# A selective-scan layer: the stretch ahead of the first scan rewritten

## The diff under test

The two filling passes are replaced by a `first()` on each engine. The first sequence has tiles of its own, laid into the scan's buffers `H` and `dA`, and semaphores of its own; the second sequence's feed-forward layer and norms run between. Norms of the first sequence use VectorE's `bn_stats` and `bn_aggr` with a square root on ScalarE; part of the second sequence's norm is on GpSimd. The four x projections go to four banks, and the products with `u` are issued tile by tile. `DT` and `UT` of the first sequence are written on chip, and the first two blocks of `Bd` are built by VectorE. GpSimd does the counter increments, and further ones for what is skipped. Blanks of region 0 are stored by ScalarE's queue in `first()`, those of region 1 by SyncE's in the first scanning pass.

```diff
-    def steps(engine, step, ready=()):
-        step(-2, False, False, False, True)
-        for s, n in ready:
-            engine.wait_ge(s, n)
-        step(-1, False, False, True, True)
+    def steps(step):
         step(0, True, False, True, True)
...
+    bank = [pUB[:, m // 2, m % 2 * T:(m % 2 + 1) * T] for m in range(KI)]
...
+    def blank(engine, region, i):
+        lo = (i * GS + 1) * EL
+        engine.dma_start(dram["diag"][region:region + 1, lo:lo + GS * EL].rearrange(...), X2[...]).then_inc(d_blank, 16)
...
 # SyncE, in step
+                    if b == 0 and n % 3 and n < 3 * FILLS // 2:
+                        blank(sp, 1, n - 1 - n // 3)
...
 # ScalarE
+            def first():
+                act.wait_ge(p_var, 1)
+                nc.scalar.activation(sd0, mv[:, :, 1], ACT.Sqrt, bias=EPS).then_inc(p_sd, 1)
...
+                act.wait_ge(zero, at(1))
+                for i in range(FILLS // 2):
+                    blank(nc.scalar, 0, i)
+                act.wait_ge(x_in, at(32))
+                mean_of(nc, act, ln1, root1, X, junk, norm1[0], 1)
+                squares_of(nc, act, ln1, X, junk, norm1[0], norm1[1], 1)
+                root_of(nc, act, ln1, root1, norm1[1], norm1[2], 1)
+                for i in range(FILLS // 2, FILLS):
+                    blank(nc.scalar, 0, i)
+                for i in range(2):
+                    act.wait_ge(t1, at(2 + i + 1))
+                    nc.scalar.activation(XNT[:, :, i * PAIR * P:(i + 1) * PAIR * P], pA[:, :, :], ACT.Copy, bias=1.0).then_inc(t1_out, 1)
+                for seq in (2, 3):
+                    act.wait_ge(p_var, seq)
+                    nc.scalar.activation(sd0, mv[:, :, 1], ACT.Sqrt, bias=EPS).then_inc(p_sd, 1)
...
+                for what, m in (("tap", 0), ("tap", 1), ("u", 0), ("tap", 2), ("u", 1), ("tap", 3), ("u", 2), ("u", 3)):
...
+                for pair in range(2):
...
+                for m in range(KI):
+                    act.wait_ge(p_z, m + 1)
+                    nc.scalar.activation(zo0[m], bank[(m + 2) % KI], ACT.Silu).then_inc(z_done, 1)
...
 # VectorE
+            def moments(x, js):
+                for j in js:
+                    last = nc.vector.bn_stats(stats[:, j, :], x[:, j, :])
+                settle(last)
...
+            def step_size(m):
+                dve.wait_ge(p_soft, m + 1)
+                settle(nc.vector.tensor_tensor(w0[:, m, :], taps0[:, m, :], e0[:, m, :], ALU.subtract))
+                nc.vector.tensor_tensor(DT[:, m, :], w0[:, m, :], relu0[:, m, :], ALU.add).then_inc(du_in[m], 16)
+                dve.wait_ge(du_in[m], at(16))
+                nc.vector.tensor_tensor(w0[:, m, :], DT[:, m, :], U[:, m, :], ALU.mult).then_inc(p_du[m], 1)
...
 # GpSimd
+            for s in counters:
+                pool.sem_inc(s, START)
+            for s, n in skipped:
+                pool.sem_inc(s, n)
...
+                step_size(1)
+                step_size(3)
...
 # TensorE
-            for s in counters:
-                pe.sem_inc(s, START)
...
+                for m in range(KI):
+                    project_first(bank[m], 0, m, p_xs)
+                for k in range(KI):
+                    pe.wait_ge(u_done, at(k + 1))
+                    mix(k, pP[:, :], c["bc_w"], 0, mm_bc)
+                    mix(k, bank[0], c["dt_w"], 0, p_dt)
+                    if k:
+                        mix(k - 1, bank[1], c["dt_w"], P, p_dt)
...
+                pe.wait_ge(z_done, at(KI))
+                force(0, 0, 0)
+                force(0, 0, 1)
```

More of the change, by code:

```diff
@@ L253, in step @@
                         sp.dma_start(X[:, :, :], tokens_of("x", a)).then_inc(x_in, 16)
-                    if scan and n % 2 == 0 and seq < 2 * NBLK - 1:
+                    if scan and n % 2 == 0 and seq < 2 * NBLK - 1 and (b or n):
                         load_block(b, seq + 1, GN * b + n)
-                    if scan and n in when["load 2"]:
+                    if scan and b and n in when["load 2"]:
                         load_du(b, 2 + when["load 2"].index(n))
@@ L287, in step @@
                         load_block(q, 0, GN * q - 2)
-            sp.dma_start(X[:, :, :], tokens_of("x", 0)).then_inc(x_in, 16)
+            sp.dma_start(x0, tokens_of("x", 0)).then_inc(p_x, 16)
             constants()
-            sp.wait_ge(zero, at(1))
-            steps(sp, step)
+            first()
+            steps(step)
             sp.wait_ge(o_st, at(16 * NB))
@@ L364, in step @@
                         last.then_inc(decay, 1)
+                    if b == 0 and n == 0:
+                        for m in (2, 3):
+                            act.wait_ge(p_tu, m + 1)
+                            nc.scalar.activation(UT[:, m, :], Y[m - 2][:, :], ACT.Copy).then_inc(du_in[m], 16)
                     if proj and n in when["keep u"]:
@@ L567, in _ @@
[L567 to L585, removed]
+            def settle(ins):
+                links[0] += 1
+                ins.then_inc(p_link, 1)
+                dve.wait_ge(p_link, links[0])
+            def moments(x, js):
+                for j in js:
+                    last = nc.vector.bn_stats(stats[:, j, :], x[:, j, :])
+                settle(last)
@@ new lines, in collect, with whiten @@
+            def collect(done):
+                for j in range(NJ):
+                    last = nc.vector.bn_aggr(mv[:, j, :], stats[:, j, :])
+                last.then_inc(done, 1)
+            def whiten(out, x, sd, ready, done, count):
+                dve.wait_ge(ready, count)
+                settle(nc.vector.reciprocal(rs0, sd))
+                for j in range(NJ):
+                    last = nc.vector.tensor_scalar(out[:, j, :], x[:, j, :], mv[:, j, 0:1], rs0[:, j:j + 1], ALU.subtract, ALU.mult)
+                last.then_inc(done, 1)
@@ new lines, in convolve_first @@
+            def convolve_first(m):
+                for i in range(1, DC):
+                    j = DC - 1 - i
+                    if i == 1:
+                        dve.wait_ge(p_tap, m + 1)
+                    else:
+                        dve.wait_ge(p_conv, (DC - 1) * m + i - 1)
+                    nc.vector.scalar_tensor_tensor(out=taps0[:, m, i:], in0=bank[m][:, 0:T - i], scalar=c["conv_w"][:, m, j:j + 1],
+                                                   in1=taps0[:, m, i:], op0=ALU.mult, op1=ALU.add).then_inc(p_conv, 1)
@@ new lines, in relu_first, with build @@
+            def relu_first(m):
+                dve.wait_ge(p_abs, m + 1)
+                nc.vector.tensor_scalar(relu0[:, m, :], bank[m] if m < 2 else Y[m - 2][:, :], c["dt_b"][:, m:m + 1], 0.0,
+                                        ALU.add, ALU.max).then_inc(p_relu, 1)
+            def build(seq):
+                for i in range(2):
+                    nc.vector.tensor_tensor(Bd[:, seq, i, :].rearrange("p (j t s) -> p j t s", j=NJ, s=2),
+                                            mask.unsqueeze(1).unsqueeze(3).to_broadcast([P, NJ, HP, 2]),
+                                            BT[:, :, 4 * seq + 2 * i:4 * seq + 2 * i + 2].unsqueeze(2).to_broadcast([P, NJ, HP, 2]),
+                                            ALU.mult).then_inc(d_in[seq], 8)
@@ new lines, in give_h, with give_ut @@
+            def give_h(i):
+                dve.wait_ge(t2, at(2 + i + 1))
+                for k in range(KM):
+                    last = nc.vector.tensor_scalar(hT[:, k, i * PAIR * P:(i + 1) * PAIR * P], pA[:, k, :], c["norm_w"][:, k:k + 1],
+                                                   c["norm_b"][:, k:k + 1], ALU.mult, ALU.add)
+                last.then_inc(h_out, 1)
+            def give_ut(m):
+                dve.wait_ge(p_tu, m + 1)
+                nc.vector.tensor_copy(UT[:, m, :], pP[:, :]).then_inc(du_in[m], 16)
@@ new lines, in first @@
+            def first():
+                nc.vector.memset(X2[:, :, :], 0.0).then_inc(zero, 1)
+                nc.vector.memset(one[:, :], 1.0).then_inc(k_one, 1)
+                dve.wait_ge(p_x, 16)
+                moments(x0, range(NJ))
+                collect(p_var)
+                whiten(xn0, x0, sd0, p_sd, p_n1, 1)
+                dve.wait_ge(k_abs, 1)
+                link(nc.vector.reduce_max(mx[:, :], wabs[:, :, :].rearrange("p k f -> p (k f)"), AX.X))
+                dve.wait_ge(k_row, 1)
+                link(nc.vector.reduce_max(mx1[:, :], pm[0:1, 0:P], AX.X))
+                dve.wait_ge(k_col, 1)
+                link(nc.vector.tensor_scalar(sc[:, 0:1], pm[:, P:P + 1], 1.0 / QMAX, None, ALU.mult))
+                link(nc.vector.reciprocal(sc[:, 1:2], sc[:, 0:1]))
+                link(nc.vector.tensor_scalar(sc[:, 2:3], sc[:, 0:1], 0.5, None, ALU.mult))
+                link(nc.vector.tensor_scalar(wq[:, :, :], wk[:, :, :], sc[:, 1:2], ROUND, ALU.mult, ALU.add))
+                link(nc.vector.tensor_scalar(wabs[:, :, :], wq[:, :, :], ROUND, QMAX, ALU.subtract, ALU.min))
+                link(nc.vector.tensor_scalar(wq[:, :, :], wabs[:, :, :], -8.0, sc[:, 2:3], ALU.max, ALU.mult))
```

(190 more changed lines are left out.)

127 lines of the change are left out of this document (98 added, 29 removed).

## The computation

```python
x = x + 0.5 * ffn(layernorm(x))          # int4-rounded kernel, bias, low-rank part
x = x + attn(layernorm(x))
x = x + 0.5 * ffn(layernorm(x))

# attn(x), 512 channels, 64 states
h = layernorm(x) * norm_w + norm_b
x_ssm, z = split(h @ Win)
x_ssm = silu(causal_conv4(x_ssm) + conv_b)
dt = softplus(x_ssm @ dt_w + dt_b)
B, C = x_ssm @ Bp, x_ssm @ Cp
state_t = state_(t-1) * exp(dt_t * A) + (dt_t * x_t) * B_t     # A = -exp(A_log)
y_t = sum over states of state_t * C_t
out = x + ((y + x_ssm * D) * silu(z)) @ Wout
```

## Where the time went without the edit

| what | us |
|---|---|
| runs (3) | 5342.42, 5358.86, 5360.93; median 5358.86 |
| profiled execution, its own time | 5360.27 |
| its span | 5358.5 |
| GpSimd busy | 5020.4 (94%) |
| VectorE busy | 4882.4 (91%) |
| TensorE busy | 4832.5 (90%) |
| ScalarE busy | 3908.3 (73%) |
| GpSimd's product of states and C, L618 | 4783.7 in 2048 instructions |
| VectorE's scan, L528 | 4640.1 in 4096 instructions |

### Its profile

How to read it: one execution, slowest core, us unless ns; L and a number is a source line. 1 busy time by engine, 2 the same in 40 slices (tenths; PEclk the granted TensorE clock), 3 DMA queues, 4 the chain that set the end, 5 groups by cost and what they waited for, 6 DMA issues and landing times.

```text
span 5358.5 us, 189344 instructions
## 1 busy us (share of the span) xinstructions
PE 4832.5 (90%) x85070; PEld 2903.5 (54%) x85070; DVE 4882.4 (91%) x4595; ACT 3908.3 (73%) x6661; POOL 5020.4 (94%) x2310
## 2 busy tenths in 40 slices
PE   4798989989999998989989999898999989899887
PEld 2455555555555555555555555555555555555554
DVE  1699999999999999999999999999999999999996
ACT  4767787777778677786777778777786777867564
POOL 0699999999999999999999999999999999999997
PEclk8899999999999999999999999999999999999999
DMA  6465665756556566665656556565665656557553
GB/s 174 161 170 192 180 185 190 177 199 180 188 185 182 192 171 202 179 184 189 180 197 181 189 179 181 197 172 194 183 176 192 173 198 171 190 183 180 187 188 115
DMA packets 578860, 976.04 MB, mean 182 GB/s; under 512 B 294881, under 2 KB 328450, under 8 KB 510466
## 3 DMA queue, kind: packets, MB, share of 16 engines
q1 hardware_dynamic: 313858, 961.82, 56.1%
q10 hardware_dynamic: 264192, 2.11, 3.4%
HBM read 875.74 MB, written 88.08 MB: 180 GB/s over the span
## 4 chain that ended last, share of the span: by engine, by line
PE 35%; POOL 26%; DVE 21%; issue 10%; ACT 4%; DMA 3%; SPq 0%; DVEq 0%; ACTq 0%; POOLq 0%
POOL H L618 23%; DVE H L528 18%; PE pUB L685 14%; PE Y L709 12%; PE pP L649 4%; PE pP L643 3%; DVE cv L479 2%; DMA Bd<-scratch_diag 2%; ACT dA L362 2%; PE pA L723 1%; POOL duo L605 1%; POOL dto L599 1%; POOL lnv L594 1%; ACT L362 1%; PE pA L729 1%
## 5 line engine op out<-in xcount | busy, mean ns | idle before, releaser
L618 POOL TENSOR_TENSOR H<-H,Cb 128x1024 f32<-128x1024 f32 x2048 | 4783.7, 2372 | 151.3 <-DVE H L528 141.9
L528 DVE TENSOR_TENSOR_SCAN H<-dA,pUB 128x512 f32<-128x512 f32 x4096 | 4640.1, 1199 | 244.1 <-PE pUB L685 219.8
L362 ACT ACTIVATE dA<-DT,w_negA 128x512 f32<-128x512 f32 x4096 | 2623.9, 713 | 1226.0 <-DVE H L528 1222.2
L685 PEld LDWEIGHTS pUB<-Bd,UT 64*64 64x64 f32 x65536 | 1867.5, 134 | 1439.1 <-DVE H L528 683.7
L685 PE MATMUL pUB<-Bd,UT 64*64 64x128 f32 x65536 | 2236.7, 275 | 413.3 <-DVE H L528 320.9
L709 PE MATMUL Y<-H,w_ident 64*64 64x512 f32 x16384 | 1971.2, 596 | 5.9 <-POOL H L618 4.9
L709 PEld LDWEIGHTS Y<-H,w_ident 64*64 64x64 f32 x16384 | 596.7, 135 | 611.1 <-issue 599.7
L643 PE MATMUL pP<-hT,w_Win 128*128 128x512 f32 x512 | 265.8, 643 | 19.8 <-DVE cv L479 12.6
L649 PE MATMUL pP<-U,w_dt_w 128*128 128x512 f32 x512 | 259.7, 631 | 5.1 <-DVE absv L542 3.7
L362 ACT ACT_TABLE_LOAD x178 | 228.4, 1283 | 6.5 <-DVE H L528 3.3
L479 DVE SCALAR_TENSOR_TENSOR cv<-pP,w_conv_w,cv 128x511 f32<-128x511 f32 (+2 forms) x192 | 139.2, 725 | 30.0 <-ACT cv L300 29.7
(11 more groups left out here) (80 smaller groups left out, 1745.1 us busy)
## 6 DMA issues: line engine op xcount, KB each, us to landing
Cb<-scratch_c SPq DMA_DIRECT2D x512, 1024.0 KB, 5.3
Bd<-scratch_diag SPq DMA_DIRECT2D x512, 512.0 KB, 6.2
scratch_diag<-H SPq DMA_DIRECT2D x16, 1024.0 KB, 15.2
scratch_z<-zo SPq DMA_DIRECT2D x64, 256.0 KB, 5.7
scratch_dt<-dto SPq DMA_DIRECT2D x64, 256.0 KB, 6.4
scratch_ut<-uto SPq DMA_DIRECT2D x64, 256.0 KB, 5.6
DT<-scratch_dt SPq DMA_DIRECT2D x64, 256.0 KB, 5.1
UT<-scratch_ut SPq DMA_DIRECT2D x64, 256.0 KB, 5.6
```

The lines of the kernel that those rows point to most:

```text
L362: last = nc.scalar.activation(dA[:, n % DAR, j, :], DT[:, k, :], ACT.Exp, scale=c["negA"][:, k, GS * blk + j:GS * blk + j + 1])
L528: last = nc.vector.tensor_tensor_scan(H[:, u % HR, 2 * i + j, :], dA[:, n % DAR, 2 * i + j, :], pUB[:, i, :].rearrange("p (t s) -> p s t", ...
L618: nc.gpsimd.tensor_tensor(h[:, j:j + 2, :], h[:, j:j + 2, :], Cb[:, blk % 2, j:j + 2, :], ALU.mult).then_inc(times_c, 1)
L685: last = nc.tensor.matmul(out, UT[rows, k, j * P + h * HP:j * P + h * HP + HP], Bd[rows, blk % 2, i, j * P:(j + 1) * P].rearrange("p (t s) ...
```

## Forecast, written ahead of the run

The prediction took operations ahead of the first scan to run one at a time, each waiting for the last, with the loop left unchanged but for its first pass: 5359 - 88 + 8 = 5279 us, range 5256 to 5312.

## Timing with the edit

The edit saved 1.5% of the run time.

| what | before | after |
|---|---|---|
| median, us | 5359.9 (5342.42 to 5361.07, 4 runs) | 5272.36 (5268.96 to 5277.24, 4 runs) |
| ratio | | 0.9845, 95% interval 0.9823 to 0.9867 |
| profiled execution, its own time and span | 5360.27, 5358.5 | 5275.21, 5272.6 |
| first scan starts, us | 176.06 | 86.03 |
| last scan instruction starts, us | 5311.0 | 5224.4 |

The account below looks back on a forecast made before the run.

Parts of the forecast that it names:

- What is taken off ahead of the scan appears at the end: Whole kernel: what the change takes off the 176 us before the first scan should appear nearly whole at the end.
- The price of the loop: Scanning loop: every sequence costs about 305 us on GpSimd, left alone by the change but for its first pass.
- Projections at 46 us, 11 earlier: Before the projections: little gain expected, start at 46 us, as ScalarE handles the second sequence's norm and transposes in between.
- First x tile, tap, four convolutions and last SiLU 14.2 us, remaining products about 5: From the projections' start: x tile 3.4 us, tap 0.7, convolutions 9.4, SiLU 0.7, products about 5, giving 66 us.
- Then ScalarE orders everything, 19 to 22 us: Last stretch before the first scan: seven table loads of 1.28 us and some sixteen 0.6 us passes set 19 to 22.
- The first pass gives 8 us back: First scanning pass: eight 1 MB blank stores meet loads of C and B, later units await step sizes; 8 us allowed.
- The slower outcome named: First scanning pass: each of eight blank stores holds loads 15.2 us, 122 lost against 88 won, 5393 us; slower 0.03.

## Review

### Why the prediction was right, and where its steps were not

The forecast was 5279 us, within 5256 to 5312; measured were 5272.36.

The main cause, measured: before the first scan the stretch was a series of single waits, and the change took them out. The first scan starts at 86.0 us instead of 176.1, and that shift of 90.0 us arrives at the end as 85.9 us of span. Putting x and z back through one bank alone moved the first scan back by 28.1 us, dt tile by tile through one bank alone by 22.2, the turned u*dt of two tiles through HBM alone by 15.0. The three together moved it by 53.2 us and undid 65% of the gain in the ratio to the kernel before (0.9946, where the change has 0.9845).

The 36.8 us that remain can be placed by comparing the traces of the kernel with the three undone and of the kernel before, but were isolated only in part. Ahead of the projections lie 15.9 us (they start at 57.57 us before and at 41.63 with the three undone; at 40.35 in the changed kernel). Giving the second and third norm of the first sequence back to ScalarE alone moved the start of the projections by 5.9 us and the first scan by 3.8. In the projections lie 10.4 us, some 7 of them in the first tile: before, ScalarE's program had the second sequence's norm ahead of the first tile's SiLU, and that norm waited for its input to land at 66.01 us, although the convolution had ended at 64.45. From the chain of waits of the kernel before:

```profile
46.66 19.33 DMA X<-in_x
66.01 1.72 ACT junk L71 x8
...
71.14 0.72 ACT U L308
```

Between the first and the fourth dt product lie 8.2 us; 3.8 of them are two waits of 1.9 us in which an earlier tile's u*dt was turned through the same bank. The other 2.3 us lie before and behind that. The second sequence's norms between the dt tiles cost little there: the fourth tile's product ended at 155.2 us and ScalarE took it up at 156.3.

Point by point:

- *What is taken off ahead of the scan appears at the end.* It does: the time from the first to the last scan instruction went from 5134.9 to 5138.4 us, and where three orders were undone, singly and together, a first scan later by 15.0, 22.2, 28.1 and 53.2 us made the profiled span end 13.4, 20.2, 36.5 and 60.1 us later. The price of the loop was misread, which the sum does not use: a sequence was put at about 305 us on GpSimd, where GpSimd is busy some 314 us for each (5020.4 over sixteen) and a pass takes 319 to 326 from its first scan to the next one's.
- *Projections at 46 us, 11 earlier, as ScalarE handles the second sequence's norm and transposes in between.* Missed: 40.35 us, 17.2 earlier. The first product ran at 10.00 us instead of 13.46, and the second sequence's work on ScalarE hardly delayed the first one's norms: the roots of the second and third started 0.4 and under 0.1 us after VectorE had the variances. What came late was TensorE: it turned the last norm's result, ready at 30.3 us, only from 35.4 on, behind the second sequence's feed-forward products. The last wait was not a norm at all, but the landing of `Win`, 2.0 us after the projections' input was ready; in the profiled executions of the three kernels with the turned u*dt through HBM, dt tile by tile, or all three orders undone, the input came last, and the projections started at 41.6 to 41.9 us.
- *First x tile, tap, four convolutions and last SiLU 14.2 us, remaining products about 5.* Both held: 14.1 us from 40.35 to 54.5, and 4.9 to 59.4. (With 46 us the terms add to 65.2, which the forecast rounded up to 66.)
- *Then ScalarE orders everything, 19 to 22 us.* This step failed, in mechanism and by 4.6 us over its upper end, which the sum used: 26.6 us from 59.4 to 86.03. ScalarE's own part was sized well, 18.7 us with the table load and the first decay. But the chain of waits goes through TensorE, which works on 32 product instructions of dt and z from 60.0 to 74.0 us, since the first transposes of u*dt stand behind them in its program; then through VectorE, which waited 3.76 us for a transpose in TensorE's queue and only then did the next tiles' sums, although their inputs were there by 72.8 us (no run moved them), so that the copy of the turned tile came at 78.82 us. ScalarE had read out the last gate at 76.15 us and loaded the table for the decays only at 79.57, 3.4 us later, when that copy was done. Another 4.5 us passed between the first decay and the first scan, in which VectorE did the third tile's step size, a copy and the second sequence's turned input, all ahead of the scan in its program. Of the changed kernel's timeline:

```profile
74.47 0.99 DVE L737 TENSOR_SCALAR hT<-pA,w_norm_w,w_norm_b 128x256 f32<-128x256 f32 x2 [3.76 <-PE pA L1006]
...
78.82 0.68 DVE L744 COPY UT<-pP 128x512 f32<-128x512 f32 x1
...
79.57 1.28 ACT L422 ACT_TABLE_LOAD   x1 [3.42 <-issue]
```

- *The first pass gives 8 us back, as its eight blank stores meet the loads of C and B.* This step failed too. GpSimd waited 6.4 us once for C, yet the first pass took 319.7 us where it took 323.7 before. The 3.5 us more between first and last scan lie in the other fifteen passes, 7.5 us more in all, and why is open: single passes differ by up to 7 us between the two kernels. With the blank stores moved ahead of the pass the kernel took 0.9843 of the time before, against 0.9845, and the first pass 324.7 us (both on another chip), as the first loads of C came later. The slower outcome named, 122 us lost to these stores, did not show at all.

That the first scan came within 2.0 us of the forecast was luck: two misses of opposite sign met, projections 5.7 us too late in the forecast and the stretch behind them 3.7 us too short. The whole came out 6.6 us below the forecast, mostly as the first scan was 2.0 us earlier and of its shift 4.1 us were lost by the end, not 8.

### What to carry to other kernels

A fill stage that runs once is priced by its chain of waits, not by busy shares: count how often each engine waits for another's result, and give each tile its own bank before making any operation faster. When one engine's program is reordered, follow the chain to the end of the stretch, through every engine, since the order of late work in a program can cost more than the work. Delays undone one at a time do not add: 65.3 us singly were 53.2 together, mostly because a store that took 10.7 us behind two large loads took 2.0 without them.

### What the runs showed of the hardware that was not expected

VectorE's products of two SBUF tiles, 128x512, took 0.69 us alone, and up to 1.58 and 1.65 us when GpSimd ran such products at the same time (its own took 1.55 and 1.60 instead of 1.27). In the timeline of the change:

```profile
80.38 1.55 POOL L901 TENSOR_TENSOR DT<-H 128x512 f32<-128x512 f32 x1
80.90 1.58 DVE L717 TENSOR_TENSOR DT<-H 128x512 f32<-128x512 f32 x1
82.01 1.60 POOL L904 TENSOR_TENSOR H<-DT,U 128x512 f32<-128x512 f32 x1
82.51 1.65 DVE L719 TENSOR_TENSOR H<-DT,U 128x512 f32<-128x512 f32 x1
```

With dt one tile at a time the two engines did these apart, and VectorE's took 0.69 us:

```profile
105.17 0.69 DVE L713 TENSOR_TENSOR DT<-H 128x512 f32<-128x512 f32 x1
105.89 0.69 DVE L715 TENSOR_TENSOR H<-DT,U 128x512 f32<-128x512 f32 x1
```

The Trainium skill, "SBUF — State Buffer", section "SBUF: two separate sides", says that VectorE and GpSimd share a port pair, which a VectorE instruction with two SBUF inputs and a GpSimd instruction that reads SBUF hold one at a time. The trace agrees nearly: where they overlap, either one's time grows, and the four instructions of the first group take 3.78 us together, where two of 0.69 and two of 1.27 one after another would make 3.92.

Loads in SyncE's queue were slow to issue while ScalarE's queue stored blanks: eight pieces of `Win` took 24.98 us to issue, where each took 0.58 to 1.14 us before, when the blank stores came after them in the same queue. No run moved these stores alone, so that they are the cause is argued. It cost about 2 us here, as the projections' input was ready at 38.35 us and they began at 40.35.

```profile
9.79 24.98 SPq L242 DMA_DIRECT2D w_Win<-in_Win  x8
```

TensorE's clock was lower where it waited between groups: with x and z through one bank the granted clock was 0.69 over the projections, where it was 1.00 in the changed kernel from 59.99 to 74.00 us without a gap. The same four instructions took 3.78 us at a granted clock of 0.50 (1.2 GHz) or 1.98 at 1.00 (2.4 GHz), and the eight groups 23.0 us in place of the 15.8 that eight times 1.98 make. Not every group behind a wait ran at the lower level, and no run here isolates what sets it.
